# A fused early-fusion block on one Trainium2 chip: seven small edits to the order and the form of its last work

## The chip, the cores and the metric

One program runs on the 8 cores of one Trainium2 chip. Each core takes 4 of the 32 samples and works alone; nothing is exchanged between cores. The metric is the device time of the slowest core in microseconds. Three runs of the kernel before gave 120.72, 120.96 and 122.5 us, median 120.96 us.

## The reference, cut to what matters

```python
h = concat([patches @ W.T + b + pos_embd, txt], axis=1)        # 36 image tokens and 32 text tokens of 256
x = layernorm(h)
# attention: 16 heads of 16 dims, a gated delta rule, one step per token
q, k = l2norm(q), l2norm(k);  alpha, beta = sigmoid(...), sigmoid(...)
S = a * (S - b * (S @ k) k^T) + b * v k^T;   o = S @ q
h = h + o @ Wout.T
x2 = layernorm(h)
# mixture of experts: top 2 of 8 by softmax of the logits, and one shared expert behind a sigmoid gate
routed = sum_e combine[e] * (silu(x2 @ w1[e]) @ w2[e])
shared = sigmoid(x2 @ gate_w) * ((silu(gate) * up) @ shared_down)
h = h + routed + shared
```

Everything is in float32.

## The kernel before, in words

The tokens of a core form two tiles: tile 0 has the 4 x 36 = 144 image tokens, tile 1 the 4 x 32 = 128 text tokens (samples of a tile side by side). The recurrence of the attention is cut into chunks of 4 tokens: 9 chunks for tile 0 and 8 for tile 1. All 17 run one after the other, since a state goes from each to the next: the text continues the image's state. A chunk is named (tile, chunk) below.

The order on each engine is written out by hand, and semaphores tie the engines together; an engine works its list strictly in order, so that a wait holds up all that stands behind it.

**VectorE (DVE)** holds the recurrence: `chunk(i, c, fill)` issues four wide instructions, `prod` (L1438), `W` (L1444), `terms` (L1456) and the next state `S` (L1463). Between them there are five gaps, numbered 0 to 4 (`fill()` runs what `gaps[i][c][gap]` holds): gap 3 stands between `terms` and `S`, gap 4 behind `S`. Other work is laid into these gaps by `spread`: inverse norms, couplings, triangular solves, and for tile 0 the normalisation behind the attention and the routing of the experts. `query_couplings` (L1402) are four small products that write `PQ`, the weights of queries against keys inside a chunk.

**GpSimd (POOL)** makes the products that the read-out sums: per chunk `read_out` issues a wide product of state and query (L1182, 1.1 us) and a small one with `PQ` (L1189). For text chunks 0 to 3 it also adds the upper half of the 20 slots onto the lower (`halved`, L1197), so that TensorE sums 10 instead of 20. `PREPARE_PLAN` and `POOL_PLAN` say how many further pieces of work follow each chunk's read-out. It also weights five of the image tile's eight experts (`weighted`, L1204); VectorE weights the other three (L1565).

**TensorE (PE)** sums those slots with an identity matrix (`output_sums`, through the helper line L441), turns the result (`heads_turned`, L614), applies the output projection, and then the experts: `first_up` and `down` for the image tile, `last_up` and `last_down` for the text tile. Each float32 matmul shows as two records in the trace. `output_sums(1, 0)` stands behind the last `first_up`, `output_sums(1, 1)` behind the third `down`, and `heads_turned(1)` behind the seventh. Between the image tile's sums and what follows there are warming matmuls (L736) that only keep the engine at work.

**ScalarE (ACT)** copies projections out of PSUM, makes the gates, the negated values of each chunk (`negated_values`, L931), the decayed state (`decay`, L918), the copies of keys into PSUM for a group of chunks (`cells`, L951 and L952), and the SiLU of the experts (`hidden`, L994).

**Routing**: `routing(i)` is a list of small VectorE steps on the router's logits. The logits are copied from PSUM to `lg` (L1497); the maximum (L1502), the shared gate's logit (`gate`, L1505) and the difference to the maximum (`less_largest`, L1509) read `lg`. The image tile's combine weights leave over SyncE to DRAM (L422) and come back spread over all partitions (L425, `wq_room<-comb_d`); the weighting of experts waits for that.

**The end**: `last_down(n)` multiplies one expert's hidden text tile with its down weights into a PSUM bank (2 matmuls of 256 columns), `added(n)` (L1600) adds it, weighted, to the output. After the ninth, SyncE stores the text output (L433).

## Time and profile before

| what | value |
|---|---|
| median of 3 runs | 120.96 us (120.72 to 122.5) |
| the profiled execution's own time | 121.73 us |
| its span on the slowest core (core 1) | 119.9 us |
| spans of the 8 cores | 117.9 to 119.9 us |
| busy: PE, DVE, POOL, ACT | 96.0, 83.7, 62.0, 39.2 us |
| mean granted TensorE clock, by core | 0.941 to 0.957 |

Busy time is what an engine spent in instructions, summed over the span; a share of it says nothing of whether the engine was waited for. The profiled execution is one run on one core, with 1.8 us outside of the span (121.73 less 119.9). All times of the trace are from the span's start.

### The profile page before, as it was taken

How to read it: one execution, taken by the hardware profiler on the slowest of the kernel's cores; microseconds unless marked ns; L12 is line 12 of the kernel's file. 1: busy time of each engine (PE TensorE's matmuls, PEld its weight loads, DVE VectorE, ACT ScalarE, POOL GpSimd, SP SyncE). 2: the span in 40 equal slices, each digit the busy share in tenths (PEclk: the TensorE clock that was granted, in tenths of full speed). 3: DMA queues.
4: the chain of work that ended last, by engine and by line, in shares of the span. 5: the costliest groups of instructions: out<-in, count | busy, mean ns of one | idle time of the engine just before them, and what ended most of it. 6: DMA issues, size and time to landing. Idle time of an engine off the chain costs nothing.

```text
span 119.9 us, 3193 instructions; the slowest of 8 cores (117.9 to 119.9 us)
## 1 busy us (share of the span) xinstructions
PE 96.0 (80%) x1240; PEld 90.0 (75%) x1240; DVE 83.7 (70%) x220; ACT 39.2 (33%) x115; POOL 62.0 (52%) x112
## 2 busy tenths in 40 slices
PE   6968999888530009989999995896999998999960
PEld 6956888778430019979999995795999997999840
DVE  1003388879997999999878999989997134743440
ACT  4000372687923364134131465312200201722000
POOL 3000135169999999986976909978893001000000
PEclk9999999999999555899999999999999999999999
DMA  3987000000029999970000000700000010000001
GB/s 80 207 256 237 6 0 5 0 8 0 5 93 213 268 287 355 284 268 0 0 0 0 8 0 22 201 0 0 5 0 0 5 49 0 0 0 0 0 5 44
DMA packets 3578, 8.73 MB, mean 73 GB/s; under 512 B 620, under 2 KB 2540, under 8 KB 3308
## 3 DMA queue, kind: packets, MB, share of 16 engines
q1 hardware_dynamic: 2444, 7.17, 20.8%
q10 hardware_dynamic: 1120, 1.37, 4.3%
q8 instruction: 10, 0.16, 0.6%
q14 instruction: 4, 0.03, 0.1%
HBM read 8.25 MB, written 0.28 MB: 71 GB/s over the span
## 4 chain that ended last, share of the span: by engine, by line
PE 52%; POOL 14%; DMA 12%; DVE 9%; issue 7%; ACT 1%; SPq 1%; POOLq 0%; DVEq 0%
PE bank L441 37%; DMA patch_room<-w_patch 6%; PE bank L686 6%; DMA wq_room<-comb_d 5%; PE bank L736 4%; POOL qk_prod L1098 4%; POOL read L1182 2%; DVE S L1463 1%; DMA comb_d<-comb 1%; PE bank L561 1%; POOL pool_room L381 1%; POOL X L1138 1%; DVE prod L1438 1%; POOL read L1189 1%; SPq L408 1%
## 5 line engine op out<-in xcount | busy, mean ns | idle before, releaser
L441 PE MATMUL bank<-read,cst 128*128 128x128 f32 (+2 forms) x140 | 18.4, 296 | 11.6 <-POOL read L1189 10.6
L441 PEld LDWEIGHTS bank<-read,cst 128*128 128x128 f32 x140 | 17.9, 211 | 12.1 <-issue 11.3
L1182 POOL TENSOR_TENSOR read<-S,qdec 128x512 f32<-128x512 f32 x16 | 18.4, 1153 | 2.3 <-DVE S L1463 2.2
L1087 POOL TENSOR_TENSOR rstd<-vare,minus_half 72x2 f32<-72x2 f32 (+1 forms) x4 | 2.5, 626 | 24.2 <-DVE vare L1284 24.2
L1463 DVE TENSOR_REDUCE S<-terms 128x128 f32<-128x640 f32 x16 | 13.1, 816 | 0.3
L918 ACT ACTIVATE terms<-S,gam 128x128 f32<-128x128 f32 x15 | 8.0, 531 | 14.0 <-DVE S L1463 14.0
L1444 DVE TENSOR_REDUCE W<-prod 128x32 f32<-128x544 f32 x16 | 11.5, 716 | 1.1 <-ACT prod L931 0.7
L736 PE MATMUL bank<-mean_w 128*128 128x128 f32 x68 | 10.6, 312 | 1.1 <-DVE mean_w L1254 1.1
L1456 DVE TENSOR_TENSOR terms<-W,bank 128x512 f32<-128x512 f32 x16 | 10.8, 678 | 0.4 <-DVE W L1434 0.3
L1438 DVE TENSOR_TENSOR prod<-S,bank 128x512 f32<-128x512 f32 x15 | 10.2, 683 | 1.2 <-ACT bank L952 0.9
L441 PE MATMUL bank<-x,wu 128*128 128x144 f32 (+1 forms) x80 | 10.6, 285 | 0.5 <-DVE patch_room L1587 0.5
L441 PEld LDWEIGHTS bank<-x,wu 128*128 128x128 f32 x80 | 10.1, 191 | 0.9 <-DVE patch_room L1587 0.6
L736 PEld LDWEIGHTS bank<-mean_w 128*128 128x128 f32 x68 | 9.8, 224 | 1.2 <-DVE mean_w L1254 1.1
L1189 POOL TENSOR_TENSOR read<-W,PQ 128x128 f32<-128x128 f32 x17 | 7.9, 465 | 4.3 <-DVE W L1444 4.3
L686 PE MATMUL bank<-heads_room,wd 128*128 128x144 f32 x64 | 8.8, 290 | 1.2 <-DVE heads_room L1565 1.2
L686 PEld LDWEIGHTS bank<-heads_room,wd 128*128 128x128 f32 x64 | 8.1, 190 | 1.5 <-DVE heads_room L1565 1.4
L1600 DVE SCALAR_TENSOR_TENSOR out_s<-bank,comb,out_s 128x256 f32<-128x256 f32 x9 | 4.4, 484 | 6.1 <-PE bank L441 6.1
L441 PE MATMUL bank<-xc,wq_room 128*32 128x36 f32 (+3 forms) x112 | 8.0, 240 | 0.1
L441 PE MATMUL bank<-wd,patch_room 128*128 128x256 f32 x32 | 7.7, 379 | 0.0
L441 PEld LDWEIGHTS bank<-xc,wq_room 128*32 128x32 f32 (+1 forms) x112 | 6.9, 145 | 0.6 <-DVE xc L1278 0.3
L441 PE MATMUL bank<-xc,wu 128*128 128x128 f32 (+1 forms) x48 | 6.6, 283 | 0.0
L931 ACT ACTIVATE prod<-X 128x32 f32<-128x32 f32 x16 | 4.1, 259 | 7.2 <-DVE W L1444 7.2
(152 smaller groups left out, 185.2 us busy)
## 6 DMA issues: line engine op xcount, KB each, us to landing
wu<-w_up SPq DMA_DIRECT2D x1, 2048.0 KB, 10.6
wd<-w_down SPq DMA_DIRECT2D x1, 2048.0 KB, 17.2
wq_room<-comb_d SPq DMA_DIRECT2D x1, 648.0 KB, 5.6
patch_room<-w_patch ACTq DMA_DIRECT2D x2, 256.0 KB, 4.7
wsu<-w_shared_up SPq DMA_DIRECT2D x1, 512.0 KB, 11.2
patch_room<-patches SPq DMA_DIRECT2D x3, 144.0 KB, 5.8
wq_room<-w_qkvg ACTq DMA_DIRECT2D x1, 320.0 KB, 8.8
wq_room<-w_qkvg SPq DMA_DIRECT2D x1, 256.0 KB, 9.2
```

The source lines that it names most:

```text
L441: mm = pe.matmul(dst, l, r, start=(n == 0), stop=(n == len(pairs) - 1))
L686: mm = pe.matmul(bank[5 + blk][:, 0:t], wd[:, e, f, cols] if e < E else wsd[:, f, cols], hs[0][:, e, f, :], start=(n == 0 and f == 0), sto ...
L736: pe.matmul(bank[3][:, 0:P], mean_w[:], mean_w[:], start=True, stop=True)
L918: act.activation(terms[:, :, :, C], S[:, g], ACT.Copy, scale=gam[i][:, c, C - 1, 0:1])\
L1098: pool.tensor_tensor(out[:, :, :, at:at + c + 1], q[:, :, :, c:c + 1].to_broadcast([P, B * KD, CHUNKS[i], c + 1]), k[:, :, :, 0:c + 1], AL ...
L1182: pool.tensor_tensor(read_slots(i, c)[:, 0:DH], S[:, g].rearrange("p r j -> p j r").unsqueeze(3).to_broadcast(shape), qdec[i][:, c].unsque ...
L1189: pool.tensor_tensor(read_slots(i, c)[:, DH:DH + C], W[i][:, c].rearrange("p r s -> p s r").unsqueeze(3).to_broadcast(shape), PQ[i][:, c]. ...
L1438: dve.tensor_tensor(prod[:, :, :, 0:DH], S[:, g].unsqueeze(2).to_broadcast(shape), keys.unsqueeze(1).to_broadcast(shape), ALU.mult)\
L1444: dve.tensor_reduce(W[i][:, c], prod[:], AX.X, ALU.add, negate=True).then_inc(dve_w, 1)
L1456: dve.tensor_tensor(terms[:, :, :, 0:C], W[i][:, c].unsqueeze(2).to_broadcast(shape), ends.unsqueeze(1).to_broadcast(shape), ALU.mult)\
L1463: dve.tensor_reduce(S[:, g + 1], terms[:], AX.X, ALU.add).then_inc(dve_S, 1)
L1600: dve.scalar_tensor_tensor(out_s[1][:], bank[5 + n % 2][0:TOK[1], 0:D], comb[1][:, 0, e:e + 1], out_s[1][:], ALU.mult, ALU.add).then_inc(d ...
```

## The change

Seven edits. (1) `negated_values(0, 1)` moves forward on ScalarE, ahead of `queries(0)`. (2) `query_decays(0)` moves forward on GpSimd, ahead of the first piece of `solving(0, 2)`. (3) `query_couplings(0)` move from gap 4 to gap 3 of chunk (0, 2). (4) In the routing, `gate` and `less_largest` read the logits from PSUM and not from `lg`. (5) The text's sums are cut 3 + 3 and not 4 + 2, and all six chunks are halved first on GpSimd, with `POOL_PLAN` to match. (6) `hidden(5)`, `hidden(6)` and `hidden(E)` move ahead of the `decay` of their chunk on ScalarE. (7) The ninth `last_down`, its addition and the text's store are made in two halves of 128 columns, the second in bank 4.

```diff
+LAST_HALVES = (slice(0, P), slice(P, D))
-SUMS = (((0, 4), (4, 7)), ((0, 4), (4, 6)))
-HALVED = SUMS[1][0][1]
+SUMS = (((0, 4), (4, 7)), ((0, 3), (3, 6)))
+HALVED = SUMS[1][-1][1]
-POOL_PLAN = (5, 1, 2, 2, 1, 1, 2, 0)
+POOL_PLAN = (5, 1, 3, 1, 2, 2, 2, 0)
...
-            for i in range(TILES):
-                if i == 0:
-                    sp.wait_ge(dve_out, 1)
-                else:
-                    sp.wait_ge(dve_acc, E + 1)
-                sp.dma_start(outs[i], out_s[i][:]).then_inc(out_stored[i], 16)
+            sp.wait_ge(dve_out, 1)
+            sp.dma_start(outs[0], out_s[0][:]).then_inc(out_stored[0], 16)
+            for half, cols in enumerate(LAST_HALVES):
+                sp.wait_ge(dve_acc, E + 1 + half)
+                sp.dma_start(outs[1][:, cols], out_s[1][:, cols]).then_inc(out_stored[1], 16)
...
+                parts = (slice(0, D),) if n < E else LAST_HALVES
+                for cols in parts:
+                    matmuls(bank[5 + n % 2 if cols.start == 0 else LAST_BANKS[-1]][0:TOK[1], cols],
+                            [(hprod[1][:, f, :] if e == E else hs[1][:, e, f, :],
+                              wd[:, e, f, cols] if e < E else wsd[:, f, cols]) for f in range(KD)], pe_last_down)
...
             cells(0, 0)
+            negated_values(0, 1)
             queries(0)
...
+                if c > 1:
+                    negated_values(0, c)
                 if c:
-                    negated_values(0, c)
                     decay(0, c)
...
-            ahead = {1: [lambda: squares(1, 0)], 2: [lambda: hidden(0)]}
+            ahead = {1: [lambda: squares(1, 0)], 2: [lambda: hidden(0)], 3: [lambda: hidden(5), lambda: hidden(6)],
+                     4: [lambda: hidden(E)]}
-                      3: [lambda: hidden(5), lambda: hidden(6), lambda: hidden(7)], 4: [lambda: hidden(E)],
+                      3: [lambda: hidden(7)],
...
+            query_decays(0)
 
             solve = solving(0, 2)
             for part in solve[:POOL_AHEAD]:
                 part()
-            query_decays(0)
             queries(0, 0)
...
-            todo = prepare + [lambda c=c: halved(c) for c in range(HALVED)]\
-                + [lambda e=e: weighted(e) for e in range(POOL_WEIGHTS)]
+            todo = prepare + [lambda c=c: halved(c) for c in range(HALVED - 1)]\
+                + [lambda: weighted(0), lambda: halved(HALVED - 1)] + [lambda e=e: weighted(e) for e in range(1, POOL_WEIGHTS)]
...
+                raw = bank[LOGITS_BANK[i]][0:s, LOGITS:LOGITS + 16 * n].rearrange("p (h e) -> p h e", h=n)
-                    dve.tensor_copy(z9[i][:, :, E:E + 1], lg[i][:, :, E:E + 1]).then_inc(dve_z9, 1)
+                    dve.tensor_copy(z9[i][:, :, E:E + 1], raw[:, :, E:E + 1]).then_inc(dve_z9, 1)
-                    dve.tensor_tensor(z9[i][:, :, 0:E], lg[i][:, :, 0:E], top8[i][:, :, 0:1].to_broadcast(shape),
+                    dve.tensor_tensor(z9[i][:, :, 0:E], raw[:, :, 0:E], top8[i][:, :, 0:1].to_broadcast(shape),
...
-                dve.scalar_tensor_tensor(out_s[1][:], bank[5 + n % 2][0:TOK[1], 0:D], comb[1][:, 0, e:e + 1],
-                                         out_s[1][:], ALU.mult, ALU.add).then_inc(dve_acc, 1)
+                for half, cols in enumerate((slice(0, D),) if n < E else LAST_HALVES):
+                    dve.wait_ge(pe_last_down, n + 1 + half)
+                    products = bank[5 + n % 2 if cols.start == 0 else LAST_BANKS[-1]][0:TOK[1], cols]
+                    dve.scalar_tensor_tensor(out_s[1][:, cols], products, comb[1][:, 0, e:e + 1],
+                                             out_s[1][:, cols], ALU.mult, ALU.add).then_inc(dve_acc, 1)
...
-            spread(query_couplings(0), [(0, 2, 4)] * C)
+            spread(query_couplings(0), [(0, 2, 3)] * C)
```

## Rows read from the trace of the kernel before

**Rows 1.** Cores: span and granted clock of two of the eight.
```profile
core 0: 119.1 us, clock 0.941
core 1: 119.9 us, clock 0.957
```
**Rows 2.** Chain of waits, core 1: start us, us, engine and line.
```profile
44.69 6.70 PE bank L441 x40
...
51.83 4.68 PE bank L441 x40
```
**Rows 3.** Timeline, POOL, core 1: start us, us, operation, count [idle before <-releaser].
```profile
25.14 1.12 POOL L400 TENSOR_TENSOR kk_prod<-heads_room 128x64 f32<-128x64 f32 x3 [3.16 <-ACT heads_room L869]
...
34.27 0.59 POOL L366 TENSOR_TENSOR X<-kin,first_k 128x192 f32<-128x192 f32 x1
...
35.05 0.45 POOL L1154 TENSOR_TENSOR gq<-gi,inv 128x144 f32<-128x144 f32 x1
```
**Rows 4.** Timeline, ACT, core 1, from 22 to 27 us.
```profile
23.17 0.40 ACT L878 ACTIVATE heads_room<-bank 128x288 f32<-128x288 f32 x1
23.97 0.53 ACT L907 ACTIVATE gate_t<-gate_z,half_gate 128x32 f32<-128x32 f32 x2 [0.39 <-DVE gate_z L1299]
...
24.70 0.36 ACT L869 ACTIVATE heads_room<-bank 128x256 f32<-128x256 f32 x1
```
**Rows 5.** Timeline, DVE, core 1: the recurrence's stalls, 23 to 61 us.
```profile
23.62 0.18 DVE L1634 TENSOR_TENSOR X<-X,dve_room 128x24 f32<-128x24 f32 x1
...
35.83 0.46 DVE L1402 TENSOR_TENSOR PQ<-bank,gq 128x9 f32<-128x9 f32 x4
37.18 0.69 DVE L1438 TENSOR_TENSOR prod<-S,bank 128x512 f32<-128x512 f32 x1 [0.89 <-ACT bank L952]
...
60.14 0.72 DVE L1444 TENSOR_REDUCE W<-prod 128x32 f32<-128x544 f32 x1 [0.42 <-ACT prod L931]
```
**Rows 6.** Timeline, PE: the first image sums on cores 2 and 5, the longest and the shortest.
```profile
44.28 7.55 PE L441 MATMUL bank<-read,cst 128*128 128x128 f32 x40 [10.61 <-POOL read L1189]
...
44.54 6.07 PE L441 MATMUL bank<-read,cst 128*128 128x128 f32 x40 [10.60 <-POOL read L1189]
```
**Rows 7.** The page's slices, core 1: granted TensorE clock in tenths, 3 us each.
```profile
PEclk9999999999999555899999999999999999999999
```
**Rows 8.** Timeline, core 1: gate logit of either tile on DVE, POOL beside it.
```profile
68.30 0.60 DVE L1505 COPY z<-lg 72x2 f32<-72x2 f32 x1
...
103.59 0.13 DVE L1505 COPY z<-lg 128x1 f32<-128x1 f32 x1
...
67.81 1.07 POOL L1182 TENSOR_TENSOR read<-S,qdec 128x512 f32<-128x512 f32 x1
```
**Rows 9.** Timeline, PE, core 1: the text's second sums, and their turning.
```profile
83.83 4.57 PE L441 MATMUL bank<-read,cst 128*128 128x64 f32 x40
...
92.31 0.65 PE L614 MATMUL bank<-o_lane,cst 128*32 128x64 f32 x32
```
**Rows 10.** POOL's timeline: halving; then busy times in a window, columns named.
```profile
75.39 1.69 POOL L1197 TENSOR_TENSOR read<-read 128x320 f32<-128x320 f32 x2
...
core 1: us, PE busy (x) PEld busy (x) DVE busy (x) ACT busy (x) POOL busy (x), PEclk, DMA share, GB/s
77.00:86.00 9.00, 7.71 (x64) 7.50 (x65) 8.24 (x13) 2.30 (x8) 7.25 (x9) 1.00 0.06 21
```
**Rows 11.** Timeline, DVE, core 1: weighting, last chunk, last outputs.
```profile
78.51 0.68 DVE L1565 TENSOR_TENSOR heads_room<-heads_room,wq_room 128x288 f32<-128x288 f32 x1 [0.51 <-DMA wq_room<-comb_d]
...
87.69 1.13 DVE L1438 TENSOR_TENSOR prod<-S,X 128x512 f32<-128x512 f32 x1
...
89.49 1.59 DVE L1410 TENSOR_REDUCE o_lane<-read 128x32 f32<-128x640 f32 x2
```
**Rows 12.** Timeline, core 1, last addition; then DMA issues: KB, us to landing.
```profile
115.86 0.48 DVE L1600 SCALAR_TENSOR_TENSOR out_s<-bank,comb,out_s 128x256 f32<-128x256 f32 x1 [0.38 <-PE bank L441]
...
out<-out_s SPq DMA_DIRECT2D x1, 128.0 KB, 3.1
...
out<-out_s SPq DMA_DIRECT2D x1, 128.0 KB, 1.7
```

More of the change, by code:

```diff
@@ L426, in _ @@
                          .to_broadcast([P, (E + 1) * TOK[0]])).then_inc(comb_in, 16)
-            for i in range(TILES):
-                if i == 0:
-                    sp.wait_ge(dve_out, 1)
-                else:
-                    sp.wait_ge(dve_acc, E + 1)
-                sp.dma_start(outs[i], out_s[i][:]).then_inc(out_stored[i], 16)
-            for i in range(TILES):
-                sp.wait_ge(out_stored[i], 16)
+            sp.wait_ge(dve_out, 1)
[3 more added lines that the diff above has]
+                sp.dma_start(outs[1][:, cols], out_s[1][:, cols]).then_inc(out_stored[1], 16)
+            sp.wait_ge(out_stored[0], 16)
+            sp.wait_ge(out_stored[1], 32)
         @block.tensor
@@ L723, in last_down @@
                     pe.wait_ge(act_hs, E + 2 + LAST_HIDDEN.index(e))
-                matmuls(bank[5 + n % 2][0:TOK[1], 0:D],
-                        [(hprod[1][:, f, :] if e == E else hs[1][:, e, f, :],
-                          wd[:, e, f, :] if e < E else wsd[:, f, :]) for f in range(KD)], pe_last_down)
+                parts = (slice(0, D),) if n < E else LAST_HALVES
[3 more added lines that the diff above has]
+                              wd[:, e, f, cols] if e < E else wsd[:, f, cols]) for f in range(KD)], pe_last_down)
             def last_tokens_turned():
@@ L1493, in step @@
                     return part
+                raw = bank[LOGITS_BANK[i]][0:s, LOGITS:LOGITS + 16 * n].rearrange("p (h e) -> p h e", h=n)
                 def logits():
                     dve.wait_ge(pe_router, i + 1)
-                    dve.tensor_copy(lg[i][:], bank[LOGITS_BANK[i]][0:s, LOGITS:LOGITS + 16 * n].rearrange("p (h e) -> p h e", h=n)
-                                    [:, :, 0:E + 1]).then_inc(dve_lg, 1)
+                    dve.tensor_copy(lg[i][:], raw[:, :, 0:E + 1]).then_inc(dve_lg, 1)
                 def largest(part):
@@ L1593, in added @@
                 e = LAST_DOWN[n]
-                dve.wait_ge(pe_last_down, n + 1)
                 if n == 0:
```

## The prediction

> **What bounds the kernel now.** I read the spans first, then the chain of waits, then the engines' timelines around each edit. The spans [rows 1] tell which core to predict for. Core 1 is the longest at 119.9 us only since its last store took 3.1 us to land, where core 0's same store took 1.7 [rows 12]. The execution's own time was 121.73 us, that is 1.8 us around its span. Core 0's 119.1 plus 1.8 gives 120.9, the median of the runs (120.96). So the sum is made against 121.73 in core 1's trace, and what it moves is taken from 120.96 for the forecast, which assumes that a late landing store is as rare afterwards.
>
> The chain has three stretches that matter here. From 25 to 44.6 us it runs through POOL without a gap; before, POOL waits 3.16 us for one ScalarE copy, the keys of tile 1 [rows 3]. From 44.7 us it is on PE: the image's sums, 6.70 and 4.68 us for 40 records each [rows 2], then projection and normalisation. There the recurrence on DVE waits for PE's results, as its `W` at 60.14 us does, through ScalarE [rows 5]. Then DVE holds it up to the last outputs at 89.49 to 91.1 us [rows 11], but PE is later than that: it reaches the turning of the text's heads only at 92.31 us [rows 9], and from there PE runs almost without a pause to the last addition at 115.86 us [rows 12].
>
> **Edit 1, negation forward: +0.6 us.** `negated_values(0, 1)` needs the first solve, whose last subtraction ends at 23.62 + 0.18 = 23.80 us [rows 5]. ScalarE stands ready for it from about 23 us. Today it uses that time for the two instructions of `queries(0)`, the second from 23.17 us, and still waits 0.39 us for the gate logits, then starts the gates at 23.97 and the tile's keys at 24.70 [rows 4]. Afterwards `queries(0)` is queued behind the wait: negation at 23.84, the two copies from 24.0 and 24.3 (about 0.3 us from start to start), gates at 24.57, keys at 25.3. That is 0.6 us later, for all behind it, and POOL's 25.14 becomes 25.74. POOL has no slack from there to the sums [rows 2, 3], so PE's 44.69 moves by 0.6 as well. What DVE gains by having the negation early it gives back at 60.14, as the next part tells. If the delay were absorbed, the term is 0. The first image sums also run in part at the low level of TensorE's clock (1.2 GHz, five tenths in the slices from 42 us [rows 7]), and over the cores, all starting near 44.4 us, the same 40 records took 6.07 to 7.55 us [rows 6]. If the low stretch falls differently after the shift, the term moves by up to half of that spread, 0.7, either way. I take 0.6, the shift itself, since nothing in the rows says that the low stretch grows.
>
> **Edits 2 and 3, couplings forward: 0.** DVE stalls 0.89 us at 37.18 for the copies of keys, which wait for `PQ`, written from 35.83 behind the state's reduction [rows 5]. POOL's `gq` ends at 35.50 today; moved ahead of the piece of nearly 0.6 us at 34.27 [rows 3] it would end at 34.9, but with edit 1's 0.6 it ends at 35.5. DVE, at gap 3 one reduction of 0.82 us before 35.83, so from about 35.1, then waits some 0.5 us for it, writes `PQ` from 35.6 instead of 35.83, and `prod` starts near 36.95 instead of 37.18. This gains DVE 0.2 us, and at most the 0.89 without edit 1. But POOL works off a backlog from there through the first sums, and at 60.14 DVE waits for what hangs on PE. So nothing of it reaches the end; its bounds are 0 and -0.2. Queued behind the new wait is only the state's reduction.
>
> **Edit 4, logits from PSUM: -0.4 us.** The copy of two numbers takes 0.60 us for tile 0, from 68.30 to 68.90, and 0.13 us for tile 1. Beside the first, a POOL product over SBUF runs from 67.81 to 68.88, and the copy ends with it; beside the second POOL is idle [rows 8]. So the copy stands behind POOL. From PSUM it should cost about 0.13 us and the next step start 0.4 earlier (0.52 to the next start becomes 0.12). The next steps up to the conversion of indices take to about 68.9 us, just when POOL's product ends; should one of them stand behind POOL instead, all is given back: bounds 0 and -0.45. The routing lies on DVE's chain and ahead of the weights' way over DRAM, so both get it. The Trainium skill ("SBUF — State Buffer", Who interferes with whom) says that a copy in a two-port mode, and a two-input operation with both inputs in SBUF, lock the port pair shared with GpSimd, and that one SBUF input at most does not. The rows agree for the copy; by that rule `less_largest` is freed as well and this term stays at -0.4.
>
> **Edit 5, six chunks from halves: -0.9 us.** PE's text sums: the second group's 40 records take 4.41 us to the next start (83.83 to 88.24, 0.110 each, although they have only 64 columns); 96-column records took 4.68/40 = 0.117 [rows 2, 9]. Afterwards it is 20 records of 96 columns, 2.3 us: PE saves 2.1 us and is ready to turn the heads at 92.31 - 2.1 = 90.2. The turning also needs DVE's last outputs, which end at 89.49 + 1.59 = 91.08 [rows 11]. POOL pays two more halvings, 0.85 us each [rows 10], 1.7 us in all. Of the 9 us from 77 to 86 POOL is busy for 7.25 [rows 10], so 1.75 are idle and just take them in; working through its list I find the last read-out 0.3 us later, and so the outputs at 91.4. The turning then starts at 91.4 instead of 92.3: -0.9. Bounds: -1.2 if POOL loses nothing, about 0 if the two halvings come out in full (91.1 + 0.85 is within 0.4 of 92.3, and a DVE instruction held up by them costs the rest). The earlier first group (three chunks instead of four) only makes PE wait later for the first weighted expert.
>
> **Edit 6, hidden units forward: 0.** Each decay is wanted only by the state's reduction, which has `prod`, `W` and `terms` of about 0.7 us each ahead of it [rows 5], so the SiLUs ahead of it are covered. PE gets through the up products earlier and then waits for the weights from DRAM: at 78.51 DVE still waits 0.51 us for them [rows 11]. If that cover is gone, the state's reduction would wait, up to 0.6 us.
>
> **Edit 7, the end in halves: -0.1 us.** The last addition takes 0.48 us from 115.86, and the store follows [rows 12]. PE's last eight records of 128 columns at about 0.117 us end 0.07 us later than four of 256 did (0.87). The second half's addition costs about 0.35 us by the slope of DVE's instructions with size: 0.06 us gained. The issue of the first store lies beside the second addition. Half the bytes, or 512 B in a row instead of 1,024, may land sooner or later: the two landings of 1.7 and 3.1 us [rows 12] are all that bounds it; I take -0.05, with 0.3 either way.
>
> **Sum**: 0.6 - 0.4 - 0.9 - 0.1 = -0.8 us: 121.73 becomes 120.9 for an execution like the profiled one, and the median 120.96 becomes 120.2.
>
> **Rivals.** (a) *The forward negation costs nothing*, for instance as ScalarE's later copies are not what POOL waits for. Against it speaks POOL's wait, which names just that copy [rows 3]. Then it is 120.2 - 0.6 = 119.6 us. Chance 0.2. (b) *POOL's added halvings are not taken in.* Place: from 78 to 91 us, where halving, weighting and read-outs meet DVE's two-input instructions over SBUF. Price: DVE's `prod` with its keys in SBUF took 1.13 us at 87.69 beside POOL's weighting, where others took 0.69 with keys in PSUM [rows 5, 11]: 0.44 us for one such meeting; there are four places (three weightings, one `prod`). By the page of the skill just named the later of the two is blocked for the other's whole instruction, up to 0.85 us a meeting, which would put this case near 122. With rows alone: two more meetings (+0.9) and a POOL that is 0.85 late in place of 0.3 make the outputs end near 92.7, the term of edit 5 becomes +0.4 and the total +0.5: 121.5 us. It decides once the last outputs end behind 92.3 + 0.1 us on the old scale, since the gain of edits 4 and 7 only pays for most of edit 1. Chance 0.13. (c) *The TensorE clock falls* in one of PE's new pauses (near 78 and 90 us, 1 to 2 us each). It did so in the pause of 10.6 us before the image's sums [rows 6]. The granted clock stays at its full level (2.4 GHz) in every slice from 51 us on [rows 7]. Price: 40 records at full clock are about 4.7 us [rows 2], so the low stretch cost 1.4 to 2.9 there [rows 6]; I take 1.5: 121.7. Chance 0.05. (d) *The edits act on nothing*, as a term is covered by something not seen (the port moves to another routing step, the outputs stay behind PE): 120.9. Chance 0.17. My forecast keeps 0.45.
>
> **Numbers.** 120.2 us. The range takes in (a) and (d) and the clock's and the store's bounds and (b): 119.3 to 121.5. A difference of over 2% (2.4 us) is about what a measurement of this kernel can tell from no change: faster than 118.5 needs (a), edit 5 at its bound and edits 2 and 3 counting in full, 0.04; slower than 123.4 needs (b) with all four meetings, and (c), 0.02; within 0.94.
>
> **What would show it.** Edit 1: POOL's first product of tile 1 begins 0.6 us later against the last subtraction of the first solve; if it does not, (a). Edits 2 and 3: the stall of 0.89 is smaller and one before the state's reduction is new. Edit 4: L1505's successor 0.1 us after its own start in tile 0. Edit 5: the second text sums in 2.3 us, and the turning named as waiting for DVE's outputs; if it waits over 1.5 us, (b). A granted clock below full behind 60 us shows (c). A start of the image's sums that is not later, or a last-outputs time that moves by more than 0.5 against the forecast, would make the prediction wrong.

## The result, and the profile after

The changed kernel takes 120.80 us (median of 20 runs, 120.22 to 121.31) where the kernel before takes 121.40 (20 runs on the same chips, 120.72 to 122.50): a ratio of 0.9955, 95% interval 0.9933 to 0.9977. That is 0.54 us less, by the interval 0.28 to 0.81. The forecast was 120.2 from 120.96, or 0.76 less. The base itself was 0.44 too low: the three runs shown of before had a median of 120.96, its twenty have 121.40.

The profiled execution took 120.52 us; its spans are 117.8 to 118.5 (before 117.9 to 119.9, where the longest was core 1 with its late store [rows 1, 12]). I set all times below against the end of the last subtraction of the first solve, since the executions come to that point up to 0.8 us apart, between 23.3 and 24.1 us over the cores of both, ahead of anything that an edit touches. Each stretch of this ledger runs from one instruction to the next and is a mean over the eight cores:

| stretch, us | before | after |
|---|---|---|
| end of the first solve to POOL's first product of tile 1's keys | 1.34 | 1.94 |
| to the start of the image's sums on PE | 19.58 | 19.62 |
| to the start of the second sums | 7.35 | 7.24 |
| to the last of the combine weights of tile 0 on DVE | 19.26 | 18.86 |
| to DVE's first weighting of an expert | 7.24 | 7.36 |
| to the start of the last outputs on DVE | 11.02 | 11.38 |
| to the start of the turning of the text's heads on PE | 2.82 | 1.74 |
| to the end of the last addition | 24.03 | 24.03 |
| to the span's end | 2.37 | 2.21 |

The edits with a price show in it: +0.60 (edit 1), -0.40 (edit 4), -1.08 and +0.36 (edit 5), 0.00 (edit 7). The -0.16 at the end is core 1's late store of before alone. Two rows scatter by themselves: that to the second sums, where the low clock lies (7.03 to 7.67 over all kernels told of here), and that to the first weighting, which is the landing of the weights (6.92 to 7.36).

**Edit 1.** The timeline of ScalarE, core 0 of the changed kernel (start us, us, engine, line, operation, count, and in brackets the idle time before it with its releaser):

```profile
23.41 0.26 ACT L933 ACTIVATE prod<-X 128x32 f32<-128x32 f32 x1 [0.89 <-DVE X L1642]
23.58 0.39 ACT L871 ACTIVATE heads_room<-bank 128x288 f32<-128x288 f32 x1
23.87 0.40 ACT L880 ACTIVATE heads_room<-bank 128x288 f32<-128x288 f32 x1
24.16 0.52 ACT L909 ACTIVATE gate_t<-gate_z,half_gate 128x32 f32<-128x32 f32 x2
...
24.88 0.36 ACT L871 ACTIVATE heads_room<-bank 128x256 f32<-128x256 f32 x1
```

and POOL's, which waits for that last copy:

```profile
25.32 1.13 POOL L401 TENSOR_TENSOR kk_prod<-heads_room 128x64 f32<-128x64 f32 x3 [3.78 <-ACT heads_room L871]
```

The negation comes first and waits 0.89 us for the solve; the two copies of `queries(0)` stand behind it, where before the second already ran at 23.17 [rows 4]. POOL's wait grows from 3.16 [rows 3] to 3.78. The steps came as forecast: set against the end of the solve, the negation starts 0.03 us behind it, the gates 0.78, the keys 1.50.

**Edit 4.** DVE's timeline, core 0, the routing of tile 0:

```profile
68.66 0.14 DVE L1511 COPY z<-bank 72x2 f32<-72x2 f32 x1
68.77 0.17 DVE L1515 TENSOR_TENSOR z<-bank,top 72x16 f32<-72x16 f32 x1
68.86 0.08 DVE L1520 MATCH_VALUE_LOAD topi<-top,lg 72x8 f32 x1
```

The copy takes 0.14 us in place of 0.60 [rows 8], and the next step starts 0.11 after the copy's start. POOL's wide product runs beside both, as it did before:

```profile
68.17 1.07 POOL L1187 TENSOR_TENSOR read<-S,qdec 128x512 f32<-128x512 f32 x1
```

**Edits 5 and 6.** PE's timeline, core 0, from the down products to the turning:

```profile
80.16 4.78 PE L686 MATMUL bank<-heads_room,wd 128*128 128x144 f32 x24 [2.68 <-DVE heads_room L1571]
84.79 2.47 PE L441 MATMUL bank<-read,cst 128*128 128x96 f32 x20
87.10 4.11 PE L686 MATMUL bank<-heads_room,wd 128*128 128x144 f32 x32
92.25 0.65 PE L614 MATMUL bank<-o_lane,cst 128*32 128x64 f32 x32 [1.04 <-DVE o_lane L1415]
```

The text's second sums take 2.47 us in place of 4.57 [rows 9]. In front of the turning PE, which ran into it without a pause before, now waits 1.04 us for DVE's outputs: the bound has changed hands. In front of the first row stands a new pause of 2.68 us, in which PE waits for the first weighted expert. After it the granted clock falls, as the page's slices of this core show:

```profile
PEclk9999999999999555699999999995999999999999
```

One slice of five tenths, about 1.2 GHz, now stands near 80 us. Busy times and the granted clock in windows of this core show it closer (columns: window and its us, busy us and instructions of PE, weight loads, DVE, ACT, POOL, then granted clock, DMA share, GB/s):

```profile
78.00:80.00 2.00, 0.00 (x0) 0.00 (x0) 1.21 (x2) 0.26 (x1) 1.92 (x4) 1.00 0.01 5
80.00:82.00 2.00, 1.84 (x8) 1.87 (x9) 1.93 (x4) 0.50 (x2) 1.21 (x2) 0.51 0.00 0
82.00:84.00 2.00, 2.00 (x12) 2.00 (x12) 1.97 (x4) 0.37 (x3) 1.58 (x3) 0.64 0.00 0
```

So rival (c) took place, on six of the eight cores. Before, no core had a slice below nine tenths behind 51 us. PE loses about 1 us by it: the first eight records after the pause take 2.26 us here and 1.22 on core 2, which kept the full clock. What covers that is told at the experiment on edit 6.

**The image's projection.** What DVE gains earlier was to be given back at its `W` near 60 us. There the wait was 0 to 0.78 us before, 0.43 in the mean of the cores (0.42 in [rows 5]); now it is 0.77 to 0.99, 0.81 in the mean. Core 0:

```profile
60.49 0.72 DVE L1449 TENSOR_REDUCE W<-prod 128x32 f32<-128x544 f32 x1 [0.78 <-ACT prod L933]
```

### The profile page after: what moved, and what is told of

Same layout as the page of the kernel before. It is cut to its first block, busy times and chain, and to the rows that moved or that the text cites. A ratio compares the mean times of both kernels' runs of the same rounds, so it can differ in the third digit from the quotient of the medians.

```text
span 118.5 us, 3165 instructions; the slowest of 8 cores (117.8 to 118.5 us)
## 1 busy us (share of the span) xinstructions
PE 95.1 (80%) x1224; PEld 89.9 (76%) x1224; DVE 84.9 (72%) x221; ACT 39.3 (33%) x115; POOL 63.5 (54%) x114
## 4 chain that ended last, share of the span: by engine, by line
PE 45%; DVE 15%; POOL 14%; DMA 11%; issue 10%; ACT 2%; POOLq 0%; DVEq 0%; SPq 0%
PE bank L441 33%; DMA patch_room<-w_patch 5%; DMA wq_room<-comb_d 5%; PE bank L738 5%; POOL qk_prod L1103 4%; DVE S L1468 3%; DVE prod L1443 3%; DVE terms L1461 2%; PE bank L748 2%; PE bank L686 2%; POOL read L1187 2%; POOL read L1194 2%; DVE o_lane L1415 1%; POOL X L1143 1%; PE bank L561 1%
## 5 line engine op out<-in xcount | busy, mean ns | idle before, releaser
L441 PE MATMUL bank<-read,cst 128*128 128x96 f32 (+1 forms) x120 | 16.3, 301 | 11.1 <-POOL read L1194 10.7
L441 PEld LDWEIGHTS bank<-read,cst 128*128 128x128 f32 x120 | 15.8, 216 | 11.5 <-issue 11.4
L686 PE MATMUL bank<-heads_room,wd 128*128 128x144 f32 x64 | 10.1, 323 | 2.7 <-DVE heads_room L1571 2.7
L686 PEld LDWEIGHTS bank<-heads_room,wd 128*128 128x128 f32 x64 | 9.6, 221 | 2.9 <-issue 2.8
L1608 DVE SCALAR_TENSOR_TENSOR out_s<-bank,comb,out_s 128x256 f32<-128x256 f32 (+1 forms) x10 | 4.5, 457 | 5.9 <-PE bank L441 5.9
L441 PE MATMUL bank<-wd,patch_room 128*128 128x256 f32 (+1 forms) x36 | 7.8, 358 | 0.0
```

Source lines behind the costliest of these rows:

```text
L441: mm = pe.matmul(dst, l, r, start=(n == 0), stop=(n == len(pairs) - 1))
L686: mm = pe.matmul(bank[5 + blk][:, 0:t], wd[:, e, f, cols] if e < E else wsd[:, f, cols], hs[0][:, e, f, :], start=(n == 0 and f == 0), sto ...
L1608: dve.scalar_tensor_tensor(out_s[1][:, cols], products, comb[1][:, 0, e:e + 1], out_s[1][:, cols], ALU.mult, ALU.add).then_inc(dve_acc, 1)
```

## The experiments

Times are ratios to the kernel before on the same chip, with the 95% interval; stretches are those of the ledger. Line numbers shift by a few where an edit takes lines out.

### Edit 1 taken out, and edit 1 alone

```diff
             cells(0, 0)
-            negated_values(0, 1)
             queries(0)
...
-                if c > 1:
-                    negated_values(0, c)
                 if c:
+                    negated_values(0, c)
                     decay(0, c)
```

> The changed kernel with edit 1 alone undone: the negation of chunk (0, 1) stands in its loop again. Theory A (the wait at the head of ScalarE's list delays all that follows): POOL's first product of tile 1 begins 1.34 us behind the first solve's end instead of 1.95, the image's sums start 0.6 us earlier, and the whole is 0.6 us faster than the changed kernel, 1.1 us (0.991) against the one before. Theory B (the 0.6 us is absorbed somewhere behind the sums): the 0.6 us is seen at POOL, but the total stays within 0.2 us of the changed kernel.

Measured: 0.9890 [0.9861, 0.9919]. The first stretch is back at 1.34, and nothing else of the ledger moved beyond the scatter of its two rows. POOL on core 0:

```profile
24.47 1.13 POOL L401 TENSOR_TENSOR kk_prod<-heads_room 128x64 f32<-128x64 f32 x3 [3.17 <-ACT heads_room L871]
```

The other six edits together gain 1.1%, and edit 1 takes more than half of it away again.

The same lines put into the kernel before:

> The kernel before with edit 1 alone. Theory A: 1.95 us from the first solve's end to POOL's product instead of 1.34, and 0.6 us slower in all (1.005), all other stretches unchanged. Theory B: the 0.6 us is seen at POOL but not in the total (1.000).

Measured: 1.0062 [1.0033, 1.0090], 0.75 us slower, with a first stretch of 1.94 and all others as before, within the scatter. Edit 1 costs 0.6 us in either company; rival (a) is out.

### Edits 2 and 3 alone

```diff
+            query_decays(0)
             solve = solving(0, 2)
...
-            query_decays(0)
             queries(0, 0)
...
-            spread(query_couplings(0), [(0, 2, 4)] * C)
+            spread(query_couplings(0), [(0, 2, 3)] * C)
```

> The kernel before with edits 2 and 3 alone. Without edit 1's delay the key-weight products are written 0.9 us earlier and VectorE's stall of 0.89 us goes; Theory A (nothing hangs on VectorE there): no stretch of the chain changes, ratio 1.000 within the interval. Rival: the earlier VectorE saves 0.2 us or more at the end.

Measured: 1.0009 [0.9971, 1.0046]. The stall goes and the time stays. DVE, core 0:

```profile
34.73 0.47 DVE L1402 TENSOR_TENSOR PQ<-bank,gq 128x9 f32<-128x9 f32 x4
35.09 0.81 DVE L1463 TENSOR_REDUCE S<-terms 128x128 f32<-128x640 f32 x1
36.09 0.69 DVE L1438 TENSOR_TENSOR prod<-S,bank 128x512 f32<-128x512 f32 x1 [0.19 <-ACT bank L952]
```

DVE's 0.89 us of waiting [rows 5] becomes 0.19, and no stretch of the ledger is shorter beyond the scatter: the image's sums wait for POOL (19.62 us against 19.58). What DVE wins it waits at `W` near 60 us: 0.85 us there in the mean of the cores, against 0.43 before and 0.48 with edit 1 alone. So it is these two edits that are given back there, not the negation.

### Edit 4 taken out

```diff
-                    dve.tensor_copy(z9[i][:, :, E:E + 1], raw[:, :, E:E + 1])
+                    dve.tensor_copy(z9[i][:, :, E:E + 1], lg[i][:, :, E:E + 1])
...
-                    dve.tensor_tensor(z9[i][:, :, 0:E], raw[:, :, 0:E],
+                    dve.tensor_tensor(z9[i][:, :, 0:E], lg[i][:, :, 0:E],
```

> The changed kernel with edit 4 alone undone (the gate's logit and the difference read the copy in SBUF). If the copy stands behind POOL's product, L1505's copy takes 0.60 us again and the stretch from the second image sums to the combine weights is 19.27 us instead of 18.86, on every core, 0.4 us slower than the changed kernel (0.999 against before). If instead the gain of edit 4 is lost in the weights' way over DRAM, the stretch is 19.27 but the next one, up to the first weighting, is 0.4 us shorter and the total the same as the changed kernel's.

Measured: 1.0008 [0.9976, 1.0040], and the stretch to the combine weights is 19.26 again, on every core, where every kernel with the edit and ten warming matmuls has 18.86. DVE on core 0:

```profile
68.25 0.61 DVE L1511 COPY z<-lg 72x2 f32<-72x2 f32 x1
68.77 0.16 DVE L1515 TENSOR_TENSOR z<-lg,top 72x16 f32<-72x16 f32 x1
```

The next step starts 0.52 us after the copy's start, and 0.11 with the edit. POOL's product beside it runs from 67.76 to 68.83, and the copy ends at 68.86. On the clock this kernel lies 0.5% behind the whole change (0.9955 [0.9933, 0.9977]), where 0.4 us would be 0.3%; as the two intervals just touch, it is the stretch that shows the gain.

### Edit 5 alone

The constants `SUMS`, `HALVED`, `POOL_PLAN` and the order of `todo` as in the change, in the kernel before.

> The kernel before with edit 5 alone (3 + 3 chunks, six halvings). Theory A: the outputs-to-turning stretch falls from 2.82 to 1.74 us, the one from the weighting to the outputs rises by 0.36, so 0.7 us faster than before (0.994). Theory B (the halvings cost nothing by themselves, the collision comes only with the other edits): 1.1 us faster (0.991).

Measured: 0.9942 [0.9917, 0.9967], 0.7 us faster. PE on core 0:

```profile
78.40 1.22 PE L686 MATMUL bank<-heads_room,wd 128*128 128x144 f32 x8
80.41 1.25 PE L686 MATMUL bank<-heads_room,wd 128*128 128x144 f32 x8 [0.80 <-POOL heads_room L1204]
81.97 1.25 PE L686 MATMUL bank<-heads_room,wd 128*128 128x144 f32 x8 [0.31 <-DVE heads_room L1565]
83.19 2.47 PE L441 MATMUL bank<-read,cst 128*128 128x96 f32 x20
...
90.65 0.65 PE L614 MATMUL bank<-o_lane,cst 128*32 128x64 f32 x32 [1.04 <-DVE o_lane L1410]
```

The turning starts 1.74 us after the last outputs' start, not 2.82, and the outputs 0.28 later (11.30 against 11.02): -0.80 from the two. The wait of 1.04 us is there as well, so it belongs to this edit.

Where the outputs lose their time shows in DVE's list. From the first weighting to the outputs DVE has no idle time over 0.04 us, on any core, in this kernel, the one before and the changed one: it waits for nothing there, POOL's read-out included. Three of its instructions got longer, the weightings of experts. The third takes 0.67 us on every core before and 0.85 to 0.88 on every core of every kernel with edit 5, since it now meets POOL. Core 0 of the changed kernel:

```profile
85.59 1.25 POOL L1187 TENSOR_TENSOR read<-S,qdec 128x512 f32<-128x512 f32 x1
86.37 0.85 DVE L1571 TENSOR_TENSOR heads_room<-heads_room,wq_room 128x288 f32<-128x288 f32 x1
```

Here 0.47 us of POOL's product are left when the weighting starts (0.47 to 0.50 over the cores). Before, POOL stood idle for 0.42 us ahead of this product, so that it began earlier against DVE and was over within 0.01 us of the weighting's start, on every core. The halving added in front has filled that idle time and pushed the product back. Of the 0.36 us, 0.19 are this meeting; 0.12 are the first weighting, which is held on some cores and not on others, and 0.04 the second.

### Edit 6 taken out

```diff
-            ahead = {1: [lambda: squares(1, 0)], 2: [lambda: hidden(0)], 3: [lambda: hidden(5), lambda: hidden(6)],
-                     4: [lambda: hidden(E)]}
+            ahead = {1: [lambda: squares(1, 0)], 2: [lambda: hidden(0)]}
...
-                      3: [lambda: hidden(7)],
+                      3: [lambda: hidden(5), lambda: hidden(6), lambda: hidden(7)], 4: [lambda: hidden(E)],
```

> The changed kernel with edit 6 alone undone (hidden 5, 6 and the shared one behind their decays). Theory: PE's single pause ahead of the first down product (2.7 us) becomes two (about 1.2 and 1.4 us), the granted clock stays full from 51 us on, and the total is the same within 0.1 us, as PE waits 1.04 us for the last outputs either way. Rival: the clock's fall costs the changed kernel something that PE's wait doesn't cover; then it is faster by 0.3 us or more.

Measured: 0.9971 [0.9939, 1.0004], not told apart from the whole change (0.9955 [0.9933, 0.9977]). What the edit does is to gather PE's idle time into one pause, and with it the clock comes down. Without it all eight cores keep the full level behind the image's sums, and PE's idle time lies in several pieces: 0.97 us ahead of the shared up products, and these. Core 0:

```profile
78.57 1.22 PE L686 MATMUL bank<-heads_room,wd 128*128 128x144 f32 x8 [0.58 <-DVE heads_room L1570]
80.10 1.25 PE L686 MATMUL bank<-heads_room,wd 128*128 128x144 f32 x8 [0.32 <-POOL heads_room L1208]
81.99 1.25 PE L686 MATMUL bank<-heads_room,wd 128*128 128x144 f32 x8 [0.64 <-DVE heads_room L1570]
...
90.66 0.65 PE L614 MATMUL bank<-o_lane,cst 128*32 128x64 f32 x32 [1.04 <-DVE o_lane L1414]
```

At full clock the groups of down products are 0.32 and 0.64 us apart, 0.96 together, as PE waits for the next weighted expert. With the clock down (PE's timeline of the changed kernel above) these two waits are gone, the 24 records run on for 4.78 us, and the about 1 us that they lose fills the waits. Within the changed kernel cores 0 and 3 say the same: with pauses of 2.68 and 2.67 us, the one fell and the other did not, and both take 4.63 us from the first down product to the second sums (80.16 to 84.79, 80.02 to 84.65). Where these waits don't cover it all, PE's wait at the turning does: on core 7 the second sums start 6.40 us after the first weighting, on core 2 at full clock 5.77, and core 7 waits 0.43 us for DVE's outputs in place of 1.04. That wait was left on every core, from 0.43 to 1.04, and the turning starts 1.74 us after the last outputs' start with the edit and without, on all cores: the fall costs nothing here. The edit's term is 0, and so is rival (c)'s price.

### Edit 7 taken out, and its waits in the old order

```diff
-LAST_HALVES = (slice(0, P), slice(P, D))
+LAST_HALVES = (slice(0, D),)
...
-            sp.wait_ge(out_stored[1], 32)
+            sp.wait_ge(out_stored[1], 16)
```

> The changed kernel with edit 7 alone undone (last product, addition and store whole). Theory: 24.03 us from the turning to the end of the last addition and 2.2 to the end, as in the kernel before and in the changed one: no difference (within 0.05 us). Rival: the halves save 0.1 us or more that the traces of two kernels with other arrivals of their inputs hide.

Measured: 0.9977 [0.9953, 1.0001], not told apart from the whole change. The ledger is sharper: from the turning to the end of the last addition it takes 24.20 us, on every core, where both the kernel before and the changed one take 24.03. Neither of the two expectations named that. So this kernel without the halves is 0.17 slower there than the kernel before, which has no halves either: something else of the edit costs time. DVE on core 0, three neighbouring additions:

```profile
112.92 0.48 DVE L1608 SCALAR_TENSOR_TENSOR out_s<-bank,comb,out_s 128x256 f32<-128x256 f32 x1 [0.38 <-PE bank L441]
113.84 0.48 DVE L1608 SCALAR_TENSOR_TENSOR out_s<-bank,comb,out_s 128x256 f32<-128x256 f32 x1 [0.43 <-PE bank L441]
114.70 0.48 DVE L1608 SCALAR_TENSOR_TENSOR out_s<-bank,comb,out_s 128x256 f32<-128x256 f32 x1 [0.38 <-PE bank L441]
```

The idle time before an addition alternates between 0.38 and 0.43 us, where it was 0.38 for each of the last five before, the last of them in [rows 12]. One thing in the code differs for all nine additions: the wait for PE's product had come first, and the change put it behind that for the addition before. The last product and its addition, core 0 of the kernel before:

```profile
113.61 2.75 PE L441 MATMUL bank<-wd,patch_room 128*128 128x256 f32 x12
116.40 0.48 DVE L1600 SCALAR_TENSOR_TENSOR out_s<-bank,comb,out_s 128x256 f32<-128x256 f32 x1 [0.38 <-PE bank L441]
```

and PE of the kernel with edit 7 taken out:

```profile
111.79 2.80 PE L441 MATMUL bank<-wd,patch_room 128*128 128x256 f32 x12
```

The product ends at 116.36 and the addition starts 0.04 us later; here it ends at 114.59, and the addition of 114.70 (above) starts 0.11 later. It is so on all cores: 0.04 us at each of the nine additions before, 0.11 to 0.15 at each of them here. And PE itself is 0.05 later twice: these 12 records take 2.80 us in place of 2.75, the four of the shared expert in front 1.08 in place of 1.03. By the code a product waits for the addition two before it, which frees its bank; that this is why PE is held is my reading. 0.07 and twice 0.05 are the 0.17.

The order of the waits was still a guess from the code, so the next kernel tries it, on top of edit 1 taken out:

```diff
+                dve.wait_ge(pe_last_down, n + 1)
                 if n == 0:
                     dve.wait_ge(act_h1, 1)
                     dve.wait_ge(dve_comb, TILES)
                 else:
                     dve.wait_ge(dve_acc, n)
                 for half, cols in enumerate((slice(0, D),) if n < E else LAST_HALVES):
-                    dve.wait_ge(pe_last_down, n + 1 + half)
+                    if half:
+                        dve.wait_ge(pe_last_down, n + 1 + half)
```

> The changed kernel with edit 1 undone and, in the last additions, the wait for the product ahead of the one for the addition before it, as the kernel before had it (edit 7 turned the two around). Theory: that order is what makes the tail with edit 7's halves undone 24.20 us and not 24.03; so with the halves and the old order the turning-to-last-addition stretch is 23.86 us, 0.17 less than the changed kernel's 24.03. Rival: the 0.17 comes from the shape of something else; then it stays 24.03.

Measured: 0.9892 [0.9846, 0.9938], and a tail of 23.93 in place of 24.03, on all cores, between the 23.86 and the 24.03 of the two expectations. The idle times are 0.38 again, and the additions start 0.04 us after their products' ends:

```profile
111.53 0.48 DVE L1608 SCALAR_TENSOR_TENSOR out_s<-bank,comb,out_s 128x256 f32<-128x256 f32 x1 [0.38 <-PE bank L441]
112.40 0.48 DVE L1608 SCALAR_TENSOR_TENSOR out_s<-bank,comb,out_s 128x256 f32<-128x256 f32 x1 [0.38 <-PE bank L441]
113.26 1.24 DVE L1608 SCALAR_TENSOR_TENSOR out_s<-bank,comb,out_s 128x256 f32<-128x256 f32 x3 [0.38 <-PE bank L441]
```

Four kernels now stand side by side, from the turning to the end of the last addition:

| us | PE's wait first | PE's wait last |
|---|---|---|
| whole | 24.03 (before) | 24.20 (edit 7 out) |
| in halves | 23.93 (this kernel) | 24.03 (the change) |

With the waits as they were the halves gain 0.10, and the new order takes just that back. With a whole last addition it costs 0.17, as the hand-over to the last addition is then 0.07 later; the first half of the ninth starts 0.07 us after its product in either order, so that there PE's 0.10 alone is lost. The time of this kernel is not told apart from the kernel with edit 1 taken out (0.9890), as 0.1 us is below what these runs resolve.

### The first weighting ahead of the fifth halving

In the changed kernel the first weighting of an expert takes up to 1.23 us. DVE and POOL on core 0:

```profile
78.79 1.23 DVE L1571 TENSOR_TENSOR heads_room<-heads_room,wq_room 128x288 f32<-128x288 f32 x1 [0.83 <-DMA wq_room<-comb_d]
```

```profile
78.63 0.86 POOL L1202 TENSOR_TENSOR read<-read 128x320 f32<-128x320 f32 x1
```

POOL's halving has begun 0.16 us earlier and ends at 79.49, and the weighting ends 0.53 us behind it, at 80.02. My theory was that this meeting is what delays the last outputs, and that POOL in another order would take it away:

```diff
-            todo = prepare + [lambda c=c: halved(c) for c in range(HALVED - 1)]\
-                + [lambda: weighted(0), lambda: halved(HALVED - 1)] + ...
+            todo = prepare + [lambda c=c: halved(c) for c in range(HALVED - 2)]\
+                + [lambda: weighted(0), lambda: halved(HALVED - 2), lambda: halved(HALVED - 1)] + ...
```

> The changed kernel with one swap in POOL's list: the first weighting stands ahead of the fifth halving instead of behind it. Theory A (VectorE's weighting of expert 5 is held up since POOL's fifth halving has just begun): the first weighting on VectorE is 0.68 us on every core instead of up to 1.23, the stretch from it to the last outputs falls from a mean of 11.38 to about 11.05 us, 0.3 us faster than the changed kernel. Theory B (the lost time comes from POOL being late as a whole): the stretch stays at 11.3 us or more and the time is the same.

Measured: 0.9931 [0.9904, 0.9959], which overlaps the whole change's interval, and the stretch from first weighting to last outputs is 11.37, against 11.38. The theory fell, as its rival had it. The timeline of core 0 says why:

```profile
78.33 0.82 DVE L1571 TENSOR_TENSOR heads_room<-heads_room,wq_room 128x288 f32<-128x288 f32 x1 [0.31 <-DMA wq_room<-comb_d]
...
85.50 0.85 DVE L1571 TENSOR_TENSOR heads_room<-heads_room,wq_room 128x288 f32<-128x288 f32 x1
```

The first weighting (0.74 to 0.93 over the cores) now stands behind POOL's small read-out product: its mean over the cores is 0.85 us, against 0.84 in the changed kernel, where it is 0.67 on some cores and 1.23 on others. One meeting went and another took its place. And the third, the costlier one, is met as in the changed kernel (0.85); this order doesn't touch it. The same order without edit 1:

> The changed kernel with edit 1 undone and the first weighting on POOL ahead of the fifth halving. By the ledger: 0.6 us from edit 1; the swap gave nothing in the stretch from the weighting to the outputs (11.37 against 11.38), so 0.988 to 0.990 against before, as with edit 1 undone alone. If the swap's 0.2 us of the run before was real, 0.987.

Measured: 0.9912 [0.9883, 0.9942], again the same as with edit 1 taken out alone (0.9890). POOL's order is worth nothing that these runs can see.

### Five warming matmuls in place of ten

DVE's `W` near 60 us waits 0.77 us on core 0 even with edit 1 taken out, for ScalarE's negation, which stands behind a copy of what PE has turned. Ahead of the turning of the image's heads PE runs ten warming matmuls, two records each (edit 1 is out here too):

```diff
-WARM_OUT, WARM_TURN, WARM_NORM = 10, 3, 5
+WARM_OUT, WARM_TURN, WARM_NORM = 5, 3, 5
```

> The changed kernel with edit 1 undone and 5 warming matmuls instead of 10 behind the image's sums. DVE's last image outputs end 1.5 us ahead of the turning, which stands behind 2.3 us of warming. Theory: the turning starts 1.1 us earlier, VectorE's W at its wait for ScalarE gains 0.7 and its wait for the projection the rest, the stretch from the second sums to the combine weights falls from 18.86 to 17.9 or so, and the whole is 0.8 to 1.0 us faster than with edit 1 undone alone (0.981). Rival: TensorE's granted clock falls below full somewhere behind, or the recurrence on VectorE bounds the stretch at 18.5 and more; then 0.3 us or less.

Measured: 0.9800 [0.9756, 0.9843]. The stretch to the combine weights falls from 18.86 to 17.75, on all cores; beside edit 1 taken out alone (0.9890) that is 0.9% or 1.1 us. PE on core 0, with ten and with five:

```profile
56.44 2.42 PE L738 MATMUL bank<-mean_w 128*128 128x128 f32 x20
58.79 0.71 PE L614 MATMUL bank<-o_lane,cst 128*32 128x72 f32 x32
```

```profile
55.76 1.31 PE L738 MATMUL bank<-mean_w 128*128 128x128 f32 x10
57.00 0.71 PE L614 MATMUL bank<-o_lane,cst 128*32 128x72 f32 x32
```

DVE's image outputs end at 54.89 + 1.54 = 56.43 us in the second kernel, where the turning starts 0.57 us later. With ten they end at 55.75 + 1.53 = 57.28 and the turning starts 1.51 later: the warming matmuls still run, and everything stands behind them. No core has a slice below nine tenths between the image's sums and the pause near 80 us for it.

### All of what helped

Edit 1 out, five warming matmuls, the first weighting ahead of the fifth halving, the old order of waits.

> All that helped together: the changed kernel with edit 1 undone, 5 warming matmuls behind the image's sums, the first weighting ahead of the fifth halving, and the wait for the product first in the last additions. By the ledger of stretches: 0.6 (edit 1) + 1.1 (warming) + 0.1 (order of waits) + 0.1 to 0.3 (swap, the two stretches from the combine weights to the outputs 18.3 to 18.4 us together) less than the changed kernel, so 2.4 to 2.6 us less than the kernel before: 0.978 to 0.980.

Measured: 0.9766 [0.9738, 0.9794], 118.03 us against 120.81: 2.3% faster than before and 1.9% faster than the change (0.9955). Its ledger is 1.34, 19.63, 7.25, 17.75, 7.04, 11.33, 1.74, 23.93 and 2.21. The interval takes in the 0.978 to 0.979 of what I expected from its parts.

## Why the prediction was right or wrong, point by point

The direction held, and so did the terms of edits 1 and 4. Two terms failed. Edit 5 was put at -0.9 and measured -0.72: the step "The turning then starts at 91.4" leaves out the 0.15 us from DVE's last output to PE's start. Edit 7 was put at -0.1 and measured 0: the order of two waits, which the edit turns around on nine additions, stood in no term and costs the 0.10 that the halves gain.

The forecast was -0.76 and the runs give -0.54, and the level of 120.2 was 0.6 below the measured 120.80. 0.44 of the 0.6 is the base: I took the median of three runs as it stood. The other 0.16 (by the ratio 0.22) is in these two terms. The measured 120.80 lies next to rival (d)'s 120.9, edits that act on nothing; that is chance, through the base.

- **Edit 1, +0.6: right.** +0.60 in the ledger, +0.75 alone on the clock. Rival (a) had no part in it. That DVE gives back the negation's gain at `W` near 60 us was wrong in its source: with edit 1 alone the wait there is 0.48 us, before it was 0.43. It is the gain of edits 2 and 3 that is given back (0.85). One reading was off and moved nothing: the low clock stands in the slices from 39 us [rows 7], not from 42.
- **Edits 2 and 3, 0: right in size, one step wrong.** I had DVE wait some 0.5 us ahead of the state's reduction for `gq`. No such wait is there. `PQ` starts at 35.27 on core 0, where `terms` end at 34.58 + 0.68 = 35.26. I shifted POOL by edit 1's 0.6 us and left DVE where it was:

```profile
34.58 0.68 DVE L1461 TENSOR_TENSOR terms<-W,bank 128x512 f32<-128x512 f32 x1
35.27 0.47 DVE L1407 TENSOR_TENSOR PQ<-bank,gq 128x9 f32<-128x9 f32 x4
35.63 0.81 DVE L1468 TENSOR_REDUCE S<-terms 128x128 f32<-128x640 f32 x1
36.63 0.69 DVE L1443 TENSOR_TENSOR prod<-S,bank 128x512 f32<-128x512 f32 x1 [0.19 <-ACT bank L954]
```

  Core 0's first solve ends at 23.38, core 1's of before at 23.80 [rows 5], so `PQ` lies at 35.69 on the scale of rows 5: DVE went along with the keys. On core 0 `terms` of this chunk start 10.59 us after the end of the first solve before (34.29 less 23.70) and 11.20 after it in the changed kernel (34.58 less 23.38). POOL's `gq` ends at 35.14 here, so it was ready. Which of DVE's waits for the keys carries the 0.6 over, no run took apart.
- **Edit 4, -0.4: right.** -0.40, and the same when taken out. The next step did not stand behind POOL instead: it takes 0.17 us at 68.77, with POOL's product running until 69.24.
- **Edit 5, -0.9: mis-sized.** It measured -0.72 by its own two stretches (+0.36 - 1.08), -0.80 alone. (The stretch before it grew by 0.12 in this execution, but that is the landing of the weights, 7.19 with edit 5 alone and 7.24 before.) The step that failed is "the turning then starts at 91.4": I let it start where the outputs end, but it starts 1.74 us after the outputs' start, and they take 1.59. The handing over from DVE to PE is 0.15 us, and was missing from the sum. The outputs were 0.36 later, against 0.3, and that the size fits is luck: I had them wait for a read-out that comes 0.3 later, and DVE waits for none. What it loses are meetings with POOL in its weightings, 0.19 on every core at the third, 0.16 at the others. That is rival (b)'s mechanism at a small part of its price; the rival as stated, with the outputs 1.6 later, did not come. By the Trainium skill ("SBUF — State Buffer", Who interferes with whom) the later of the two engines waits for the other's instruction. The case agrees that it is held, but for less than what is left of that instruction: 0.55 us (1.23 in place of 0.68 [rows 11]) with 0.70 of the halving of 78.63 left, and 0.18 (0.85 in place of 0.67) with 0.47 of the product of 85.59 left.
- **Edit 6, 0: right**, for the reason given (from 62 us on, no state reduction has idle time over 0.04 us before it, on any core); that it would bring a pause of 2.7 us and a lower clock was no part of that step.
- **Edit 7, -0.1: mis-sized, net 0.** With the waits in the old order the halves give -0.10, where I had 0.06. The stores, put at -0.05, give nothing: they land in 1.6 us in place of 1.7, and the stretch to the span's end is 2.20 before (without core 1) and 2.21 after. What I did not cost was the order of two waits that the edit turned around on nine additions. It takes the 0.10 back.

- **Rival (c), chance 0.05, 121.7:** the condition came true on six cores and the price did not. I had counted the low stretch at 1.5 us on the path; PE's own waits, 0.96 us together for weighted experts and 1.04 for the last outputs, cover it. Rival (d) fell with edits 4 and 5, both of which act.

With the measured terms the sum is 0.60 - 0.40 - 0.72 + 0 = -0.52, beside -0.54 from the runs. The agreement to 0.02 is luck: the interval is 0.5 us wide.

## What to carry to other kernels

Before moving an instruction forward on an engine that works in order, ask what it waits for and what then stands behind it: here 0.6 us on ScalarE cost more than half of what the other edits gained. When two waits stand ahead of one instruction, their order is part of the change, and can cost as much as the edit gains (0.10 us here). When a stage is shortened, work out the new bound with the handing over between the engines in it (0.15 us here), and look at where its neighbour has time: PE's filler matmuls, written for the clock, ran past the point for which they were wanted, and halving them gained more (1.1 us) than any edit. And a base for a forecast of under 1% needs more than three runs.

## What the runs showed of the hardware

- The order in which DVE waits for two semaphores showed: with PE's wait first an addition starts 0.04 us after the end of its product, with PE's wait last 0.11 us after it. Over nine additions that cost 0.10 us with the last one in halves and 0.17 with it whole.
- A granted clock that falls to its lower level (1.2 GHz) after a pause need not cost anything. In the changed kernel it fell on five cores with a pause of 1.74 to 2.68 us; core 3 kept the full level (2.4 GHz) with 2.67. Of cores 2 and 7, both with pauses of 1.36 and 0.80, it fell on core 7 alone. The pause's length by itself does not tell it. Core 0, where it fell, and core 3, where it did not, both took 4.63 us from the first down product to the second sums.
- A DVE product of two SBUF operands that starts 0.16 us behind a GpSimd one of 0.86 takes 1.23 us in place of 0.68, and one that starts 0.78 behind a GpSimd one of 1.25 takes 0.85 in place of 0.67. Taking the first meeting away moved the hold to another pair of instructions and gained nothing.
